# The gating chain of the last feed-forward part, moved up within the second stage of the last pair

### Which function is being tuned?

```python
x = x + s * silu(L0_ffn(xn))          # first layer
xn = layernorm(x)
s = L1_attn(xn)                       # 32 heads, 8 of keys and values, rope, softmax
# L1_ffn:
base = xn @ W_base.T + b_base
gate = softmax(xf @ W_gate.T)         # 8 experts
thr = sigmoid(xf @ W_thr + b_thr) * 0.125
adapted = gate - thr[:, None]
w = adapted * (adapted >= 0)
w = w / where(sum(w) == 0, 1, sum(w))
h = einsum('nd,erd->ner', xf, A_w)    # rank 16 for each expert
moe = einsum('ner,ne,eor->no', h, w, B_w) * 2.0
x = x + s * silu(base + moe)
```

### Which lines change?

In the second stage (`i == 1`) of the last pair, `gate_shift` goes from behind the low half of the attention output to a place ahead of the fourth maximum; `gate_exps` goes from behind the last turned weights to a place ahead of `out_high`; `adapt` goes from the end of the stage to the place that `gate_shift` had, ahead of the low halves of the turned weights. The functions are the same, and so is the order among them.

```diff
@@ ScalarE, turn
                         exps(gg, *following(pp, i), (3,))
                     if smalls:
                         small_out(first + 1)
+                    if ending and i == 1:
+                        gate_exps()
...
                     if i == TB - 1 and pair_follows:
                         value_high(gg, pp + 1)
-                    if ending and i == 1:
-                        gate_exps()
@@ VectorE, turn
                         maxima(gg, *following(pp, i), (0, 1, 2))
                         inverses(gg, *following(pp, i), 0)
+                    if ending and i == 1:
+                        gate_shift()
+                    if stage_follows:
                         maxima(gg, *following(pp, i), (3,))
...
                     if ending and i == 1:
-                        gate_shift()
+                        adapt()
...
                         value_low(gg, pp + 1)
-                    if ending and i == 1:
-                        adapt()
```

### What does the profiler show before the change?

One profiled execution on the slowest core, in us unless ns is written; L12 is line 12 of the kernel. 1 busy time (PEld: TensorE's weight loads), 2 busy tenths in 40 slices (PEclk: granted clock), 3 DMA queues, 4 the chain that ended last, 5 costly groups with the idle time before them and its releaser, 6 DMA issues.

```text
span 1082.3 us, 17310 instructions
## 1 busy us (share of the span) xinstructions
PE 996.1 (92%) x5055; PEld 837.7 (77%) x5055; DVE 802.1 (74%) x1686; ACT 518.2 (48%) x1184; POOL 515.2 (48%) x495
## 2 busy tenths in 40 slices
PE   5777884689999999999999999999999999999988
PEld 4676563568888888788888888888888888888967
DVE  8787895778787777677777868687877786776454
ACT  3545553344454554454545444554545455544432
POOL 3264877465353545354435534463536454444212
PEclk9879997899999999999999999999999999999999
DMA  4063887220110011011001100100000001000103
GB/s 164 1 174 103 309 282 269 85 59 10 40 30 20 21 30 35 17 36 34 21 11 40 30 26 8 49 26 24 21 30 30 21 25 31 12 23 30 39 1 127
DMA packets 34660, 63.48 MB, mean 59 GB/s; under 512 B 4908, under 2 KB 6080, under 8 KB 34568
## 3 DMA queue, kind: packets, MB, share of 16 engines
q1 hardware_dynamic: 31824, 56.08, 16.1%
q0 software_dynamic: 2096, 6.04, 1.9%
q10 hardware_dynamic: 648, 0.23, 0.1%
HBM read 52.09 MB, written 10.24 MB: 58 GB/s over the span
## 4 chain that ended last, share of the span: by engine, by line
PE 76%; DVE 2%; issue 1%; DMA 0%; ACT 0%; SPq 0%; POOL 0%; DVEq 0%
PE PS L63 22%; PE PS L65 22%; PE PS L64 22%; PE PS L1605 8%; PE PS L1538 1%; DVE ropes L1335 0%; DMA raw<-in_attn_w 0%; DVE qT_lo L983 0%; PE PS L1591 0%; DVE PS L1350 0%; DVE ropes L1333 0%; DVE pT_lo L1371 0%; DVE attn L1433 0%; PE PS L85 0%; DVE kT_lo L979 0%
## 5 line engine op out<-in xcount | busy, mean ns | idle before, releaser
L1113 POOL TENSOR_TENSOR ropes<-ropes 128x512 f32<-128x512 f32 x80 | 104.4, 1305 | 233.3 <-DVE ropes L1335 233.3
L1211 ACT ACTIVATE pr<-PS,nmax 128x384 f32<-128x384 f32 x256 | 146.8, 580 | 130.6 <-DVE nmax L1350 130.4
L1238 ACT ACTIVATE pT_hi<-PS 128x512 fp32r<-128x512 f32 x192 | 107.0, 593 | 165.7 <-PE PS L1605 165.7
L1371 DVE TENSOR_TENSOR pT_lo<-PS,pT_hi 128x512 fp32r<-128x512 f32 x192 | 126.7, 688 | 60.1 <-ACT pT_hi L1238 58.7
L63 PE MATMUL PS<-xT_hi,wp_hi 128*128 128x512 f32 x384 | 151.4, 394 | 5.2 <-DVE ropes L1335 3.7
L65 PE MATMUL PS<-xT_hi,wp_lo 128*128 128x512 f32 x384 | 151.9, 396 | 0.5 <-issue 0.5
L64 PE MATMUL PS<-xT_lo,wp_hi 128*128 128x512 f32 x384 | 150.8, 393 | 0.0
L1335 DVE TENSOR_TENSOR ropes<-PS,sin 64x512 f32<-64x512 f32 x160 | 110.2, 689 | 5.0
L1605 PE MATMUL PS<-ident,pr 128*128 128x128 f32 x768 | 106.5, 275 | 5.7 <-issue 1.3
L1605 PEld LDWEIGHTS PS<-ident,pr 128*128 128x128 f32 x768 | 89.0, 141 | 29.2 <-issue 17.3
L63 PE MATMUL PS<-wo_hi,oT_hi 128*128 128x512 f32 (+1 forms) x260 | 106.4, 409 | 0.0
(11 more groups left out here) (264 smaller groups left out, 2259.4 us busy)
## 6 DMA issues: line engine op xcount, KB each, us to landing
raw<-in_attn_w SPq DMA_DIRECT2D x80, 256.0 KB, 2.7
raw<-in_expert_w SPq DMA_DIRECT2D x32, 256.0 KB, 6.1
x<-in_expert_w SPq DMA_DIRECT2D x28, 256.0 KB, 5.1
x<-in_x SPq DMA_DIRECT2D x16, 256.0 KB, 4.1
expert_out<-y SPq DMA_DIRECT2D x15, 256.0 KB, 4.5
xn_spill<-xn SPq DMA_DIRECT2D x8, 256.0 KB, 2.5
x_spill<-x SPq DMA_DIRECT2D x8, 256.0 KB, 3.3
x<-x_spill SPq DMA_DIRECT2D x8, 256.0 KB, 2.8
```

What stands on the lines that cost most here:

```text
L1113: pool.tensor_tensor(full[m % 2][:, :], full[m % 2][:, :], rot[m % 2][:, :], ALU.add).then_inc(roped, 1)
L1211: act.activation(pr[par][:, h, :], PS[:, SC[h], 0:WIN], ACT.Exp, bias=nmax[par][:, h:h + 1], scale=-1.0, accum_out=rsum[par][:, h:h + 1]). ...
L1238: act.activation(pT[0][:, c, :], PS[:, bank, :], ACT.Copy).then_inc(pT_hi, 1)
L1371: dve.tensor_tensor(pT[1][:, c, :], PS[:, bank, :], f32(pT[0][:, c, :]), ALU.subtract).then_inc(pT_lo, 1)
```

### What were the times without the change?

| | |
|---|---|
| time, median of three | 1084.06 us |
| the profiled execution, its own time | 1084.3 us |
| its span | 1082.3 us |
| mean granted clock of TensorE, share of full | 0.974 |
| TensorE matmul, busy | 996.1 us (92%) |
| VectorE, busy | 802.1 us (74%) |
| ScalarE, busy | 518.2 us (48%) |
| GpSimd, busy | 515.2 us (48%) |
| TensorE's share of the chain of waits that ended last | 76% |

### What happened to the run time?

The kernel now needs 0.94% less time.

The changed kernel took 1075.76 us (median of 4 runs, 1073.83 to 1076.15), the kernel before 1085.45 us (median of 4, 1083.58 to 1087.7): a ratio of 0.9906, 95% interval 0.9881 to 0.9932, or 9.7 us between the medians.

The account below looks back on a forecast made before the run. The prediction took TensorE (92% busy) to bound the kernel; 4.0 us from an earlier start and 1.2 us at full clock made 5.2 us off 1084.06, so 1078.9 us, range 1077.6 to 1080.9.

Parts of the forecast that it names:

- the sum "5.2 us off 1084.06": Whole kernel: 4.0 us from earlier transposes and 1.2 us from the full clock, taken off 1084.06 us, giving 1078.9 us.
- The main cause of the gain: Third stage, last pair: TensorE waits 3.93 us for GpSimd's gated hidden rows; moving VectorE's gating chain earlier removes this.
- The 4.0 us of the earlier start: Third stage, last pair: transposes of the hidden rows can start at 1036.2 instead of 1040.2, gaining 4.0 us.
- The 1.2 us at the full clock: Hidden rows' transposes and the products behind them: without the idle wait they run at full clock, saving another 1.2 us.
- What should not wait: Low halves behind the moved adapting: TensorE asks for the first only at 1034, so nothing should wait on their slip.
- The slip of the low halves behind adapting: VectorE, where the shift stood: adapting mostly fills idle time, so the low halves there slip by some 0.5 us.
- The exponentials fit ahead of the copy: ScalarE, before the attention output's copy: 0.57 us of idle time is about the length of the two exponentials.
- The wait for the turned hidden rows: TensorE's short wait for the turned hidden rows, about 1 us, was forecast to remain.

### Why was the prediction wrong?

The prediction was 1078.9 us with a range of 1077.6 to 1080.9; the time was 1075.76, 1.8 us below the range. The direction and the place were right. The step that failed is the last one, the sum "5.2 us off 1084.06": it took the gain of one stretch off one median and put everything ahead of that stretch at nothing, without a reason. Measured were 9.7 us between the medians. In the two profiled executions the stretch gave 5.0 us, as forecast, and what lies ahead of it another 5.4, in instructions that the change does not touch.

**The main cause of the gain was predicted.** TensorE stood still for 3.93 us in the third stage of the last pair, because VectorE adapted the gates only behind the last low half of the stage. With adapting moved into VectorE's idle time that wait is gone. The stretch, from the third stage's scores to the end of the kernel, has 47.84 and 47.83 us in two traces of the kernel before, and 42.83, 42.75 and 42.77 in three of the changed kernel: 5.0 to 5.1 us in every pair. With adapting alone put back at its old place the wait was 3.92 us again and the kernel took 1084.21 us, a ratio of 1.0005 to the kernel before.

**The 4.0 us of the earlier start** came as forecast. The transposes of the hidden rows begin 1.75 us after the scores instead of 5.76, a difference of 4.01 us.

**The 1.2 us at the full clock** measured 1.1. From these transposes to the first low-rank product it is 5.24 us instead of 6.34. Before the change the granted clock was 0.51 over the 3.0 us behind the wait, close to the lower of its levels (1.2 of 2.4 GHz), where 1.00 was granted ahead of it. When 33 more transposes, of no use to the result, filled the wait in the kernel before, the clock stayed at 1.00 and the 6.34 us became 5.50, so 0.84 of the 1.1 us are the clock; the other 0.26 go with a second wait of 0.45 us, for GpSimd's second half of the rows, which is not there in the changed kernel. The Trainium skill (TensorE: Matmul & The Clock Gate, in Part 1 on the clock gate) says that "the default state is throttled, and activity releases the throttle"; the trace agrees, in that behind idle time the clock was 0.51 and behind work without any use 1.00.

**What should not wait, didn't.** The slip of the low halves behind adapting (0.4 us against the scores, forecast 0.5) reached nobody: the accumulation after them still waited 0.90 us for TensorE. The exponentials fit ahead of the copy with 0.23 us to spare. The wait for the turned hidden rows stayed, at 1.20 us for a forecast 1 us.

**What the sum left out.** The first accumulation of attention came at 250.6 us in the profiled execution of the kernel before and at 245.1 in that of the changed one. But one program moves by as much: the changed kernel, traced three times, starts the third stage's scores at 1029.07, 1032.15 and 1036.53 us, 7.5 us apart. Two places stand out: the first layer, behind which the first accumulation came between 245.1 and 250.6 us over eight traces, and TensorE's gaps at two turns of the attention's loop, 1.1 to 3.1 us each. The clock granted over the 22 us around two of the long gaps (3.05 and 3.14 us) was 0.84; around the other two (2.88 and 2.98 us) and a short one (1.2 us) it was 1.00. The kernel before alone took between 1078.32 and 1089.71 us in 35 runs on one chip.

So part of the miss was luck. The changed kernel, run again without an edit, took 1077.78 us (median of 12, 1073.08 to 1082.76), inside the predicted range, at a ratio of 0.9949 (0.9925 to 0.9973), which holds the 5.0 us. Of these twelve runs the four with a mean granted clock of 0.972 or less took 1079.7 to 1082.76 us, the others 1073.08 to 1079.69; the four runs of the first comparison, 1073.83 to 1076.15, all had 0.973 or more.

**What stays open.** A third comparison of the two kernels, 1076.83 us (median of 6) beside 1084.17 (median of 16), gave 0.9922 (0.9903 to 0.994), and of the three intervals for this one change only one holds 5.0 us (0.9954). So the change may be worth some 3 us more than the stretch shows, because of the new order of the programs. Whole times speak against that: with adapting put back, and with only the shift moved, the programs stand in other orders than before too, and the ratios were 1.0005 (0.9976 to 1.0034) and 0.9987 (0.9971 to 1.0004). So does the long part between the first accumulation and the third stage's scores: it took 783.6 to 784.0 us in all five traces without a long gap in the loop, of old order and new. The three with long gaps, 785.4, 788.0 and 789.8 us, all have a new order. Ahead of the first accumulation the traces lean the other way: 245.1 to 248.6 us in five with a new order, 248.6 to 250.6 in three with the old. Two of the five ran on another chip than the repeats of the old order, and one program alone moved by 3.5 us, so this shows no effect of the order, but an effect of 2 or 3 us in the first layer could hide there and was not excluded.

### What carries over to other kernels?

A wait of the bounding engine for a long chain of small steps is found by asking what the first step stood behind in its engine's program: here 3 us of small steps stood behind other work of VectorE, which had idled for 2 us a little earlier. Count the lower clock behind such a wait with it: here 4 us of waiting cost 5. And before a range is given, look at how far whole runs of the unchanged kernel lie apart; a gain of 5 us in a kernel whose runs span 11 us is measured in its stretch of the trace, not in two medians of four.

### What was not expected of the hardware?

The time to the first accumulation, behind the first layer, moved by up to 5.5 us between executions, and by 3.5 between two of one program. What moved it is not shown. TensorE's wait for gathered rows was 7.2 us in the latest trace and 4.6 in one of the two earliest, but 6.8 in the other.

At two turns of the attention's loop, 205 to 209 us apart, TensorE stood for 1.1 to 3.1 us with nothing in the profile to wait for, and the length differed between executions of one program (1.45 and 3.05 us for the first turn). In all sixteen of these gaps it went with what the profile lists as instruction queue q8: in the 2 us ahead of a gap one packet of 16 KB started where it was 1.1 to 1.6 us long, and two where it was 2.9 to 3.1 us. The Trainium skill (Runtime: NRT & Kernel Launch, Instruction fetch mechanics) says that a taken branch breaks the sequential prefetch of instructions and, where its target is not at hand, stalls until that is fetched; the trace agrees, in that the gaps lie at turns of a loop and go with these packets, but no run here took the loop away to show that they are that stall. Behind gaps of 3.05 and 3.14 us the first products took 0.68 us, where those behind gaps of 2.88 and 2.98 us took 0.44.
